# A transformer layer on eight cores: the second heads' scores in front of the turning of the first heads' probabilities

## The chip, the cores and the metric

The kernel runs on one Trainium2 chip, on all eight of its cores. Each of the four batches goes to two cores, which repeat the work up to the last product and then work out half of the columns each. The cores do not talk to one another, so the time of a run is that of its slowest core, in microseconds (us) on the device.

Every core has a tensor engine (PE), a vector engine (DVE), a scalar engine (ACT), a further vector engine (POOL) and the queue that issues the loads (SP). Each of them runs its own list of instructions strictly in order; where one needs another's result it waits on a semaphore, and everything behind it in its list waits as well.

## The reference

A batch is 128 rows of 512 columns. It passes through a cross attention over 2048 context rows, a causal attention, and then six layers, which are about two thirds of the time:

```python
for i in range(DEPTH):                       # DEPTH = 6
    x = attn_layer(shift_tokens(x), Wqkv[i], q_scale[i], k_scale[i], Wo[i]) + x
    x = ffn_layer(shift_tokens(x), ln_g[i], ln_b[i], W1[i], b1[i], W2[i], b2[i]) + x

def attn_layer(x, Wqkv, qs, ksc, Wo):        # 16 heads of 64, 128 rows: one window
    q, k, v = jnp.split(x @ Wqkv, 3, -1)     # then by head
    q = l2norm(q) * qs;  k = l2norm(k) * ksc
    q, k = rotated(q, scale), rotated(k, 1 / scale)
    sim = where(mask, -max, einsum('id,jd->ij', q, k) * 8)   # each head
    out = softmax(sim, -1) @ v
    return out @ Wo
```

The feed-forward part is a layer norm, a product with W1, `a * gelu(gate)`, and a product with W2.

## The kernel before

The change lies in `local_transformer`, in the attention of the six layers. The sixteen heads are worked in two groups of eight, a = 0 (the first heads) and a = 1 (the second heads). The eight heads of a group lie in two halves, g = 0 and g = 1, of four heads each.

The order in which each engine works is written out by hand, as a tuple of steps for each engine: `ATTENTION_PE`, `ATTENTION_ACT`, `ATTENTION_DVE` and `ATTENTION_POOL` (L952 to L975). `run` walks a tuple and calls the function of each step. The same tuples serve all six layers. Nothing else sets the order: there is no planner.

What a group of heads goes through, with the steps' names:

- **scores** (PE, L1761): two masks are written into the two score banks (L1765), then eight products of queries and keys (L1772, two instructions each). A mask for half g of group 1 waits until the exponentials of half g of group 0 have been read out of the bank.
- **max** and **negate** (DVE, L1502 and L1510): the largest score of each row, and its negative times the query's inverse norm.
- **exp** (ACT, L1307): four exponentials a half, each with the sum of its row.
- **invert** and **divide** (DVE, L1516 and L1521): the reciprocal of the sums, and the probabilities times it.
- **turn_probs** (PE, L1777): the probabilities are transposed, four heads into the bank `p{a}a` and four into `p{a}b` (L1781). The first half waits for divide(a, 0), the second for divide(a, 1).
- **probs** (ACT and DVE, L1311 and L1524): both copy one of these banks to SBUF, ACT `p{a}a` and DVE `p{a}b`.
- **values** (PE, L1784): waits for both copies, then writes the mixed values into the banks `m{a}a` and `m{a}b` (L1794).
- **mix** (L1314 and L1527): ACT copies `m{a}a` and DVE copies `m{a}b`.
- **out** (PE, L1803): ("out", a, half) is four products with Wo; the first two need mix(a, 0), the last two mix(a, 1). The step ("out", 0, 1, ("turn_probs", 1)) does turn_probs(1) between its second and its third product.

Between these steps stand others that prepare weights. For most products a weight is used as a rounded high part and a low rest, and these are made here: **high** (ACT, L1329) rounds half a chunk, **low** (DVE, L1539) subtracts. **value_high** and **value_low** do this for the first value weight of the feed-forward part. value_high(0) (ACT, L1346) rounds two of its four pieces, and value_low(0) (DVE, L1554) waits for it, by this line, and subtracts the first piece:

```python
dve.wait_ge(value_high.sem, value_high.at(l - 1, t // 2 + 1))      # L1553
```

In the first layer both return at once, without an instruction. In the other five they run.

The instruction behind several of the copies (L1270 on ACT, L1443 on DVE) stands in a helper, `turned_copy`, so that copies of keys, queries, probabilities and mixed values share a line; the tile tells them apart (`probT` for probs, `straight` for mix).

Of the kernel before, what the change touches and what calls it, by code (L numbers as in the profile page):

```python
# [97 lines left out]
def two_attentions(nc, ctx, tabs, X, OUTER, ring, slot_loaded, ahead, rotary, first_scales, x_dram, ctx_dram, xw, aw):  # L98
# [851 lines left out]


ATTENTION_PE = (("product", "k0"), ("product", "q0"), ("product", "k1"), ("product", "q1", ("turn", 0)), ("scores", 0),  # L952
    ("product", "v0"), ("product", "v1", ("turn", 1)), ("turn_probs", 0), ("scores", 1), ("values", 0), ("out", 0, 0),
    ("out", 0, 1, ("turn_probs", 1)), ("values", 1), ("out", 1, 1), ("out", 1, 0))
FFN_PE = (("gate", 0), ("value", 0), ("gate", 1), ("turn", 0), ("value", 1), ("gate", 2), ("turn", 1), ("value", 2),
    ("out", 0), ("turn", 2), ("out", 1), ("out", 2))
ATTENTION_TURNS = ("q0", "k0", "q1", "k1", "p0a", "p0b", "m0a", "m0b", "p1a", "p1b", "m1a", "m1b")
ATTENTION_ACT = (("rows", 0), ("rows", 1), ("rows", 2), ("queries", 0), ("keys", 0), ("rows", 3), ("high", 0, 10, 0),
    ("high", 0, 10, 1), ("exp", 0, 0), ("exp", 0, 1), ("keys", 1), ("values", 0), ("probs", 0), ("value_high", 0), ("mix", 0, 0),
    ("exp", 1, 0), ("exp", 1, 1), ("values", 1), ("probs", 1), ("high", 0, 11, 0), ("mix", 1, 0), ("value_high", 1), ("high", 0, 11, 1), ("biases",), ("high", 0, 12, 0),  # L960
    ("high", 0, 12, 1), ("high", 0, 13, 0), ("high", 0, 13, 1))
FFN_ACT = (("x_high",), ("high", 1, 0, 0), ("gelu", 0), ("high", 1, 0, 1), ("high", 1, 1, 0), ("high", 1, 1, 1), ("high", 1, 2, 0),
    ("gelu", 1), ("high", 1, 2, 1), ("hidden", 0), ("high", 1, 3, 0), ("high", 1, 3, 1), ("gelu", 2), ("hidden", 1),
# [1 line left out]
ATTENTION_DVE = (("straight", 0), ("sums", 0), ("floor", 0), ("rotate", 0), ("straight", 1), ("sums", 1), ("floor", 1), ("rotate", 1), ("scale", 0),  # L965
    ("straight", 2), ("sums", 2), ("floor", 2), ("rotate", 2), ("straight", 3), ("sums", 3), ("floor", 3), ("max", 0, 0), ("negate", 0, 0),
    ("max", 0, 1), ("negate", 0, 1), ("rotate", 3), ("scale", 1), ("invert", 0, 0), ("divide", 0, 0), ("queries", 1),
    ("invert", 0, 1), ("divide", 0, 1), ("probs", 0), ("value_low", 0), ("max", 1, 0), ("negate", 1, 0), ("max", 1, 1), ("negate", 1, 1),
    ("mix", 0, 1), ("low", 0, 10, 0), ("invert", 1, 0), ("divide", 1, 0), ("invert", 1, 1),
    ("divide", 1, 1), ("value_low", 1), ("probs", 1), ("low", 0, 10, 1), ("mix", 1, 1), ("low", 0, 11, 0), ("biases",))  # L970
FFN_DVE = (("value_low", 3), ("x_low",), ("low", 0, 11, 1), ("low", 0, 12, 0), ("low", 0, 12, 1), ("low", 0, 13, 0), ("low", 0, 13, 1), ("hidden", 0), ("low", 1, 0, 0),
# [1011 lines left out]
```

## Time and profile before

| | |
|---|---|
| runs | 611.28 us median of 3 (606.04 to 611.62) |
| the profiled execution | 608.15 us, span of its slowest core (core 2) 606.4 us |
| spans of cores 0 to 3 | 605.1 to 606.4 us, mean granted clock 0.949 to 0.952 |
| spans of cores 4 to 7 | 584.0 to 590.6 us, mean granted clock 0.990 to 1.000 |
| PE busy | 583.0 us, 96% of the span |
| DVE busy | 427.0 us, 70% |
| ACT busy | 328.2 us, 54% |
| POOL busy | 105.1 us, 17% |
| a layer, from one to the next | about 71 us |

The span runs from the first instruction to the last. The granted clock is the share of TensorE's full 2.4 GHz that it was given. A matmul's end is modelled, so a matmul row's duration overlaps with the next one; the distance from start to start tells what an instruction costs. The same overlap, of about 0.1 us, is seen between rows of ACT and of DVE.

### The profile page before, as it was taken

How to read it: one execution, taken by the hardware profiler on the slowest of the kernel's cores; microseconds unless marked ns; L12 is line 12 of the kernel's file. 1: busy time of each engine (PE TensorE's matmuls, PEld its weight loads, DVE VectorE, ACT ScalarE, POOL GpSimd, SP SyncE). 2: the span in 40 equal slices, each digit the busy share in tenths (PEclk: the TensorE clock that was granted, in tenths of full speed). 3: DMA queues.
4: the chain of work that ended last, by engine and by line, in shares of the span. 5: the costliest groups of instructions: out<-in, count | busy, mean ns of one | idle time of the engine just before them, and what ended most of it. 6: DMA issues, size and time to landing. Idle time of an engine off the chain costs nothing.

```text
span 606.4 us, 10083 instructions; the slowest of 8 cores (584.0 to 606.4 us)
## 1 busy us (share of the span) xinstructions
PE 583.0 (96%) x3877; PEld 445.6 (73%) x3877; DVE 427.0 (70%) x636; ACT 328.2 (54%) x615; POOL 105.1 (17%) x105
## 2 busy tenths in 40 slices
PE   8999989998989999999999999999999999999997
PEld 5766667884857768877688766987688776888766
DVE  4488876767756776588774978758785778759761
ACT  4333245665334757357743786527674587536731
POOL 2310000000006300081001800045000720007010
PEclk9999999998999998899988999899988999889999
DMA  7452036226118998994589845998369954995000
GB/s 210 105 133 70 1 96 183 73 71 183 53 44 235 296 314 267 299 289 127 195 268 316 258 149 196 283 308 257 141 212 315 272 176 145 289 331 181 5 0 10
DMA packets 65850, 111.52 MB, mean 184 GB/s; under 512 B 6202, under 2 KB 18094, under 8 KB 65804
## 3 DMA queue, kind: packets, MB, share of 16 engines
q1 hardware_dynamic: 65804, 110.88, 59.5%
q8 instruction: 32, 0.52, 0.3%
q14 instruction: 14, 0.11, 0.0%
HBM read 110.74 MB, written 0.13 MB: 183 GB/s over the span
## 4 chain that ended last, share of the span: by engine, by line
PE 62%; ACT 5%; DVE 1%; issue 1%; DVEq 0%
PE proj L1663 14%; PE proj L1692 10%; PE proj L1679 10%; PE proj L1693 10%; PE score L1663 5%; ACT prob L1307 4%; PE proj L1652 3%; PE turnb L1758 2%; PE score L1772 1%; PE turnb L1872 1%; PE proj L1704 1%; PE turnb L1794 1%; PE turnb L1781 1%; ACT ring_hi L1346 1%; PE turnb L1833 1%
## 5 line engine op out<-in xcount | busy, mean ns | idle before, releaser
L1539 DVE TENSOR_TENSOR ring_raw_as<-ring_raw,ring_hi 128x1024 fp32r<-128x1024 f32 (+1 forms) x64 | 69.1, 1129 | 1.7 <-ACT ring_hi L1329 1.7
L1413 POOL TENSOR_TENSOR turned_half<-straight,cur_tab 128x512 f32<-128x512 f32 x24 | 33.8, 1410 | 190.2 <-ACT straight L1288 185.6
L1692 PE MATMUL proj<-ring_hi,x_hi 128*128 128x512 f32 x144 | 60.9, 423 | 0.5 <-ACT x_hi L1279 0.5
L1329 ACT CAST ring_hi<-ring_raw 128x1024 fp32r<-128x1024 f32 (+1 forms) x64 | 59.1, 981 | 2.0 <-DMA ring_raw<-in_L_ffn_Wqkv_dram 2.0
L1679 PE MATMUL proj<-ring_hi,x_lo 128*128 128x512 f32 x144 | 56.4, 406 | 0.0
L1539 DVE TENSOR_TENSOR chunk_low<-chunk,ring_hi 128x1024 fp32r<-128x1024 f32 (+1 forms) x44 | 48.8, 1153 | 1.2 <-ACT ring_hi L1329 1.2
L1421 POOL TENSOR_TENSOR rnorm<-ss,minus_half 128x8 f32<-128x8 f32 x24 | 44.5, 1853 | 2.5
L1679 PE MATMUL proj<-ring_hi,normed_lo 128*128 128x512 f32 (+1 forms) x116 | 44.3, 382 | 0.0
L1692 PE MATMUL proj<-ring_hi,normed_hi 128*128 128x512 f32 (+1 forms) x116 | 44.2, 381 | 0.0
L1307 ACT ACTIVATE prob<-score,negmax,rnorm 128x128 f32<-128x128 f32 x96 | 42.4, 462 | 3.3 <-DVE negmax L1510 3.3
L563 DVE TENSOR_REDUCE partmax<-score_a 128x4 f32<-128x2048 f32 x16 | 36.7, 2291 | 8.4 <-PE score_a L783 8.4
L1329 ACT CAST ring_hi<-chunk 128x1024 fp32r<-128x1024 f32 (+1 forms) x44 | 41.8, 1002 | 0.0
L471 ACT ACTIVATE prob_a<-score_a 128x1024 f32<-128x1024 f32 x32 | 31.7, 1025 | 17.0 <-PE score_a L825 16.8
L1693 PE MATMUL proj<-ring_raw_as,x_hi 128*128 128x512 f32 x96 | 38.6, 402 | 0.0
L1692 PEld LDWEIGHTS proj<-ring_hi,x_hi 128*128 128x128 f32 x144 | 28.2, 196 | 10.8 <-ACT x_hi L1279 3.3
L599 DVE TENSOR_TENSOR ring_hi_as<-ring_hi_as,prob_a 128x1024 f32<-128x1024 f32 x24 | 29.3, 1222 | 8.2 <-ACT prob_a L471 7.3
L1596 DVE TENSOR_TENSOR prob<-proj,straight 128x512 f32<-128x512 f32 (+1 forms) x18 | 11.4, 633 | 32.9 <-issue 20.0
L1288 ACT COPY straight<-proj 128x512 f32<-128x512 f32 x24 | 14.1, 586 | 37.6 <-PE proj L1679 37.6
L1679 PEld LDWEIGHTS proj<-ring_hi,x_lo 128*128 128x128 f32 x144 | 27.6, 195 | 5.6
L683 PE MATMUL unit_a<-ring_hi 128*128 128x512 f32 x64 | 27.0, 422 | 0.1
L1463 DVE TENSOR_TENSOR qkv_rows<-straight,cur_tab 128x512 f32<-128x512 f32 x24 | 16.5, 689 | 15.0 <-ACT straight L1288 14.9
L1692 PEld LDWEIGHTS proj<-ring_hi,normed_hi 128*128 128x128 f32 x116 | 24.0, 207 | 4.1 <-issue 1.5
(247 smaller groups left out, 1379.3 us busy)
## 6 DMA issues: line engine op xcount, KB each, us to landing
ring_raw<-in_L_ffn_Wqkv_dram SPq DMA_DIRECT2D x24, 1024.0 KB, 6.6
ring_raw<-in_L_ffn_W_dram SPq DMA_DIRECT2D x18, 1024.0 KB, 8.3
chunk<-in_L_ffn_W_dram SPq DMA_DIRECT2D x16, 1024.0 KB, 7.7
chunk<-in_L_ffn_Wqkv_dram SPq DMA_DIRECT2D x12, 1024.0 KB, 5.6
ring_raw<-in_L_ffn_Wo_dram SPq DMA_DIRECT2D x6, 1024.0 KB, 7.5
chunk<-in_L_ffn_Wo_dram SPq DMA_DIRECT2D x6, 1024.0 KB, 8.3
ring_raw<-in_L_ffn_W_dram SPq DMA_DIRECT2D x8, 684.0 KB, 6.4
chunk<-in_L_ffn_W_dram SPq DMA_DIRECT2D x4, 684.0 KB, 5.6
```

The source lines that it names most:

```text
L471: nc.scalar.activation(probT[:, n % 4], score[:, at:at + 2], ACT.Exp).then_inc(p_ready, 1)
L563: nc.vector.tensor_reduce(partmax[:, g, :, c], score[:], AX.X, ALU.max).then_inc(partmax_ready, 1)
L599: nc.vector.tensor_tensor(out, before, probT[:, n % 4], ALU.add).then_inc(added_ready, 1)
L1307: ins = nc.scalar.activation(prob[:, a, n], score[:, n], ACT.Exp, bias=negmax[:, a, n:n + 1], scale=rnorm[:, 2 * a + 1, h:h + 1], accum_ou ...
L1329: nc.scalar.copy(high_slot(g)[at], raw[g % SLOTS][at]).then_inc(chunk_high.sem, 1)
L1413: nc.gpsimd.tensor_tensor(turned_half[:, r % 2].rearrange("p (h d) -> p h d", h=HALF), straight[:, r % 2].rearrange("p (h d) -> p h d", h= ...
L1421: nc.gpsimd.tensor_tensor(rnorm[:, r], ss[:, r], minus_half[:], ALU.pow).then_inc(rnorm_ready.sem, 1)
L1539: nc.vector.tensor_tensor(low_part[g % SLOTS][at], raw[g % SLOTS][at], high_slot(g)[at].bitcast(F32), ALU.subtract).then_inc(chunk_low.sem, 1)
L1663: ins = nc.tensor.matmul(dst, lhs(t)[r], raw[g % SLOTS][r, t, cols], start=first and t == 0, stop=last and t == count - 1)
L1679: ins = nc.tensor.matmul(dst, lo_lhs[:, k], hi[:, k, 0:n], start=False, stop=k == 3)
L1692: nc.tensor.matmul(dst, hi_lhs[:, t], hi[:, t, 0:n], start=first and t == 0, stop=False)
L1693: nc.tensor.matmul(dst, hi_lhs[:, t], lo[:, t, 0:n], start=False, stop=False)
```

## The change

In PE's order scores(1) stands in front of turn_probs(0) instead of behind it. In ACT's order exp(1, 0) moves in front of mix(0, 0), and value_high(0) goes behind exp(1, 1). In DVE's order max(1, 0) and negate(1, 0) move in front of probs(0), and value_low(0), which stood right behind probs(0), goes behind negate(1, 1) and in front of mix(0, 1). Nothing is added or taken away, and no function changes.

```diff
 ATTENTION_PE = (...
-    ("product", "v0"), ("product", "v1", ("turn", 1)), ("turn_probs", 0), ("scores", 1), ("values", 0), ("out", 0, 0),
+    ("product", "v0"), ("product", "v1", ("turn", 1)), ("scores", 1), ("turn_probs", 0), ("values", 0), ("out", 0, 0),
     ("out", 0, 1, ("turn_probs", 1)), ("values", 1), ("out", 1, 1), ("out", 1, 0))
 ATTENTION_ACT = (...
-    ("high", 0, 10, 1), ("exp", 0, 0), ("exp", 0, 1), ("keys", 1), ("values", 0), ("probs", 0), ("value_high", 0), ("mix", 0, 0),
-    ("exp", 1, 0), ("exp", 1, 1), ("values", 1), ("probs", 1), ("high", 0, 11, 0), ("mix", 1, 0), ...
+    ("high", 0, 10, 1), ("exp", 0, 0), ("exp", 0, 1), ("keys", 1), ("values", 0), ("probs", 0), ("exp", 1, 0), ("mix", 0, 0), ("exp", 1, 1), ("value_high", 0), ("values", 1), ("probs", 1), ("high", 0, 11, 0), ("mix", 1, 0), ...
 ATTENTION_DVE = (...
-    ("invert", 0, 1), ("divide", 0, 1), ("probs", 0), ("value_low", 0), ("max", 1, 0), ("negate", 1, 0), ("max", 1, 1), ("negate", 1, 1),
+    ("invert", 0, 1), ("divide", 0, 1), ("max", 1, 0), ("negate", 1, 0), ("probs", 0), ("max", 1, 1), ("negate", 1, 1), ("value_low", 0),
     ("mix", 0, 1), ("low", 0, 10, 0), ("invert", 1, 0), ("divide", 1, 0), ("invert", 1, 1),
```

## Rows read from the trace of the kernel before

**Rows 1.** Waits of PE, over the whole span: us in total, times, longest.
```profile
PE turnb L1781 <- ACT probT L1270: 5.3, 6, 0.9
```

**Rows 2.** Timeline of PE, third layer: start, us, line, out<-in, idle before.
```profile
348.34 1.04 PE L1781 MATMUL turnb<-ident,prob 128*128 128x128 f32 x8
349.21 0.60 PE L1765 MATMUL score<-mask,ident 128*128 128x512 bf16 x2
349.74 1.16 PE L1772 MATMUL score<-keysT,qT 64*128 64x128 f32 x16
350.83 1.09 PE L1794 MATMUL turnb<-probT,qkv_rows 128*64 128x128 f32 x16
352.05 3.16 PE L1663 MATMUL proj<-ring_raw,straight 128*128 128x256 f32 x12
355.25 0.63 PE L1781 MATMUL turnb<-ident,prob 128*128 128x128 f32 x4
356.77 0.63 PE L1781 MATMUL turnb<-ident,prob 128*128 128x128 f32 x4 [0.89 <-ACT probT L1270]
```

**Rows 3.** Timeline of ACT, the same stretch of the third layer.
```profile
348.98 0.59 ACT L1270 COPY probT<-turnb 128x512 f32<-128x512 f32 x1 [0.69 <-PE turnb L1781]
349.46 1.05 ACT L1346 CAST ring_hi<-chunk 128x1024 fp32r<-128x1024 f32 x1
351.54 0.37 ACT L1270 COPY straight<-turnb 128x256 f32<-128x256 f32 x1 [1.03 <-PE turnb L1794]
352.06 0.46 ACT L1307 ACTIVATE prob<-score,negmax,rnorm 128x128 f32<-128x128 f32 x1 [0.16 <-DVE negmax L1510]
...
355.56 0.61 ACT L1300 COPY qkv_rows<-proj 128x512 f32<-128x512 f32 x1
```

**Rows 4.** Timeline of DVE, the same stretch of the third layer.
```profile
349.42 0.69 DVE L1443 COPY probT<-turnb 128x512 f32<-128x512 f32 x1 [1.15 <-PE turnb L1781]
350.54 0.69 DVE L1554 TENSOR_TENSOR chunk_low<-chunk,ring_hi 128x512 fp32r<-128x512 f32 x1 [0.43 <-ACT ring_hi L1346]
351.15 0.68 DVE L1502 TENSOR_REDUCE rowmax<-score 128x4 f32<-128x512 f32 x1
...
352.75 0.42 DVE L1443 COPY straight<-turnb 128x256 f32<-128x256 f32 x1
353.08 1.21 DVE L1539 TENSOR_TENSOR chunk_low<-chunk,ring_hi 128x1024 fp32r<-128x1024 f32 x1
354.21 0.17 DVE L1516 RECIPROCAL rsums<-psums 128x4 f32<-128x4 f32 x1
354.42 0.69 DVE L1521 TENSOR_TENSOR prob<-prob,rsums 128x512 f32<-128x512 f32 x1
...
355.94 0.69 DVE L1521 TENSOR_TENSOR prob<-prob,rsums 128x512 f32<-128x512 f32 x1
```

**Rows 5.** Line L1554 over the span: idle before it, us and times, by releaser.
```profile
  ACT ring_hi L1346: 2.2, 5
```

**Rows 6.** Timeline of PE on core 2, between the two attentions.
```profile
145.67 2.07 PE L865 MATMUL unit_a<-ring_hi_as,xnT 128*128 128x512 f32 x2 [1.41 <-DVE xnT L612]
...
152.64 1.96 PE L894 MATMUL score_a<-xnT,down 128*64 128x128 f32 x16 [0.24 <-ACT xnT L483]
```

**Rows 7.** Timeline of PE on core 3, the same two places.
```profile
144.72 1.12 PE L865 MATMUL unit_a<-ring_hi_as,xnT 128*128 128x512 f32 x2 [1.41 <-DVE xnT L612]
...
149.42 0.66 PE L689 MATMUL unit_a<-ident,xn_a 128*128 128x128 f32 x4 [0.55 <-DVE xn_a L528]
...
150.75 1.96 PE L894 MATMUL score_a<-xnT,down 128*64 128x128 f32 x16 [0.24 <-ACT xnT L483]
```

**Rows 8.** Stretches of core 2: us; busy of PE, PEld, DVE, ACT, POOL; PEclk; DMA.
```profile
146.00:148.00 2.00, 2.00 (x4) 0.51 (x4) 0.15 (x1) 0.32 (x1) 0.00 (x0) 0.50 0.85 173
...
356.00:360.00 4.00, 3.10 (x27) 2.44 (x28) 3.64 (x6) 2.62 (x5) 0.00 (x0) 1.00 0.01 3
...
376.00:380.00 4.00, 4.00 (x19) 3.36 (x18) 3.22 (x3) 2.84 (x4) 0.00 (x0) 0.81 0.94 287
```

More of the change, by code:

```diff
@@ L958 @@
 ATTENTION_ACT = (("rows", 0), ("rows", 1), ("rows", 2), ("queries", 0), ("keys", 0), ("rows", 3), ("high", 0, 10, 0),
-    ("high", 0, 10, 1), ("exp", 0, 0), ("exp", 0, 1), ("keys", 1), ("values", 0), ("probs", 0), ("value_high", 0), ("mix", 0, 0),
-    ("exp", 1, 0), ("exp", 1, 1), ("values", 1), ("probs", 1), ("high", 0, 11, 0), ("mix", 1, 0), ("value_high", 1), ("high", 0, 11, 1), ("biases",), ("high", 0, 12, 0),
+    ("high", 0, 10, 1), ("exp", 0, 0), ("exp", 0, 1), ("keys", 1), ("values", 0), ("probs", 0), ("exp", 1, 0), ("mix", 0, 0), ("exp", 1, 1), ("value_high", 0), ("values", 1), ("probs", 1), ("high", 0, 11, 0), ("mix", 1, 0), ("value_high", 1), ("high", 0, 11, 1), ("biases",), ("high", 0, 12, 0),
     ("high", 0, 12, 1), ("high", 0, 13, 0), ("high", 0, 13, 1))
```

## The prediction

> **What bounds the kernel now.** I read the page first: PE is busy for 96% of the slowest core's span, and the chain that ended last runs through PE for most of its way. So only two things can move the time: the gaps of PE, and its clock. The view of waits then shows which gap of PE in the six layers is worth a look: one before the turning of probabilities, 5.3 us in six times [rows 1]. The timeline of PE places it [rows 2]: in turn_probs(1), between the first half at 355.25 and the second at 356.77, PE is idle for 0.89 us. The row names ACT's copy of the first half as the releaser, but the code makes the second half wait for divide(1, 1). DVE ends that at 355.94 + 0.69 = 356.63 [rows 4], and PE starts 0.14 us later. I take 0.14 us as the time from a copy's or a division's end to PE's start. Followed back, the stop hangs on the eight exponentials from 352.06 to 355.56 [rows 3], on max(1, 0) at 351.15, and on the scores, which PE begins at 349.21. The other places where the chain touches this stretch are covered: values(0) at 350.83 follows the scores at once, since both copies of the first probabilities (348.98 and 349.42) run beside the scores.
>
> So the present order has a double use: scores(1) hides the copies that values(0) needs.
>
> **The change, step by step, third layer.** I set the start of the moved pair at 348.34, PE's start on turn_probs(0) now, and carry distances over from the rows.
>
> PE, scores first. They take 350.83 - 349.21 = 1.62 us, start to start. They start at 348.34 instead of 349.21, 0.87 us earlier, and end at about 350.03 (349.74 + 1.16 - 0.87). Their masks wait for the first heads' exponentials, which are over by then (ACT has already gone on to later copies). turn_probs(0) starts at 349.96 and takes 0.87 us, so PE is at values(0) at 350.83, as before. But its two copies are no longer done. ACT's copy starts 0.64 us after the turning begins (348.98 - 348.34), at 350.60; DVE's 1.08 us after (349.42 - 348.34), at 351.04, and it ends at 351.73. values(0) starts at 351.87: **a new stop of 1.04 us**.
>
> The exponentials. max(1, 0) starts at about 350.07 instead of 351.15, and exp(1, 0) could follow it by 352.06 - 351.15 = 0.91 us, at 350.98. ACT comes to it at 351.08, 0.48 us after the start of its copy (349.46 - 348.98). Four exponentials take half of 355.56 - 352.06, 1.75 us, up to 352.83. mix(0, 0) needs `m0a`, 351.54 - 350.83 = 0.71 us after values(0) starts, at 352.58, so it is ACT's order that holds it: 352.83 to 353.20. PE ends values(0) 1.22 us after its start, at 353.09, and waits until 353.3: 0.2 us. exp(1, 1) then runs to about 354.90.
>
> The step that decides. DVE has copied the probabilities by 351.73 and done max(1, 1) and negate(1, 1) by about 352.5. Next in its list now stands value_low(0), and this waits for value_high(0), which ACT reaches only behind exp(1, 1), at 354.90. Before, ACT rounded at 349.46 and DVE subtracted at 350.54, 1.08 us later, idle for 0.43 us in front of it; the same pair of waits occurs five times, 2.2 us in all [rows 5], once in each layer but the first. With the new order value_low(0) starts at 354.90 + 1.08 = 355.98. Behind it in DVE's list is mix(0, 1), 0.61 us later (351.15 - 350.54), from 356.59 to 357.01. PE needs that copy for the third product of out(0, 0). It has started that step at 353.3 and finished two products in 1.05 us (a sixth of 3.16 us each), at 354.35. It goes on at 357.15: **a stop of 2.8 us**.
>
> The rest of the way. PE does two products and two more, 2.1 us, and is at turn_probs(1) at 359.25. DVE begins low at 356.59 + 0.33 = 356.92, invert(1, 0) 1.13 us later at 358.05, divide(1, 0) at 358.26 to 358.95, so the first half is ready. invert(1, 1) follows at 358.87 and divide(1, 1) runs from 359.08 to 359.77. PE starts the second half at 359.91 instead of 356.77: **3.14 us late**. The exponentials themselves are no longer what is late; their results lie waiting for DVE. Behind this point each engine keeps its order, and the distances to it stay: value_low(1), probs(1), values(1), ACT's high and mix(1, 0) all move with it. The stop of 0.89 us is used up within the 3.14 us; 0.2 us of it is left in front of the second half.
>
> In the first layer value_high and value_low issue nothing. There mix(0, 1) runs at about 353.2 on the same scale, out(0, 0) starts at 353.3 and goes through, and the second half starts behind the first at about 356.95, 0.2 us late. What the head start gives is paid back by the stop before values(0).
>
> The loads, the queue of SP and POOL have no step in this stretch that moves; loads wait for PE's chunks and shift with them. Moving instructions within a list adds none, so no engine has more to do. The layer norm behind the attention waits for PE's last products and moves as a whole; I see no slack there that would take the delay up.
>
> Sum at an unchanged clock: 5 x 3.14 + 0.2 = 15.9 us.
>
> **The clock.** The stops may cost more than their length. In front of L865 PE stood idle for 1.41 us on both cores 2 and 3 [rows 6, 7]. On core 2 the granted clock was 0.50 right behind it, the level of 1.2 GHz [rows 8]. From the start of L865 to that of L894 core 2 took 152.64 - 145.67 = 6.97 us and core 3 150.75 - 144.72 = 6.03 us, with 0.55 us of idling in front of L689 included on core 3 alone: a fall costs 0.94 + 0.55 = 1.5 us of PE's time. The present stop of 0.89 us leaves the clock at 1.00 (356 to 360, rows 8). The new gaps are 1.04, 0.2 and 2.8 us within 6.3 us, far nearer to the place that fell than to the one that did not, and above it. The bounds are no fall, 0 us, and a fall in each of five layers, 5 x 1.5 = 7.5 us. I take three falls on the slowest core, less the 0.2 us that the last wait hides: 3 x 1.3 = 3.9 us.
>
> The Trainium skill, "TensorE: Matmul & The Clock Gate", "What's actually happening", says that the throttled state is the default and that activity releases it. By that rule alone a gap like this one would be answered by half clock in every layer, and the sum would be 15.9 + 5 x 1.3 = 22.4 us; the rows of core 3 show that a shorter gap may pass unpunished.
>
> Sum with the clock: 15.9 + 3.9 = 19.8 us. On the profiled execution of 608.15 us that is 628.0 us. The median of the runs shown is 611.28, and the same addition gives 631.1 us, which I forecast; it does not depend on which execution one starts from.
>
> **The rivals.**
>
> *The block without falls.* The gap is 2.8 us but the clock holds. 611.3 + 15.9 = 627 us. For it: core 3 held through 1.41 us. Chance 0.2, against 0.55 for the forecast.
>
> *The die's clock gives part back.* In dense stretches core 2 was granted 0.81 (376 to 380, rows 8), and the cores of its die took 14.5 to 22.4 us longer than those at about 1.00. If five stretches of some 10 us escaped that level because the load is broken up, each would save 10 x 0.19 = 1.9 us, 9.5 us in all: 622 us. Against it: in the stretch concerned the clock is 1.00 already, and the dense stretches behind it are as dense as before. The Trainium skill, same page, "Seeing it yourself", says that a limiter takes a whole die to 13/16 when three of its cores run dense matmuls, for as long as the load lasts; by that rule a gap would lift it only while it lasts. Chance 0.13.
>
> *Only an exchange.* If value_high(0) does not hold mix(0, 1), as when ACT reached it early, all six layers behave like the first: 6 x 0.2 = 1.2 us, 612.5 us. Against it speaks the plain order of the two lists. Chance 0.06.
>
> *The head start counts.* The second heads' chain starts 0.87 us earlier in six layers, and the gap of 0.89 us in turn_probs(1) closes: 6 x 0.87 = 5.2 us, 606.1 us, faster. It decides if both mix copies are done before PE needs them and the copies before values(0) cost nothing. But values(0) has no other work in front of it, so the 1.04 us stand. Chance 0.04.
>
> A further 0.02 goes to a wait that I have not seen, beyond the range. That the change does not alter the order is excluded by the tuples.
>
> **How the numbers follow.** 631 us is the forecast. The range has to hold the two cases with the block and that with relief: from 622 less 4 for the spread of the runs shown (606.04 to 611.62), 618, to 611.6 + 15.9 + 7.5 = 635, plus 4 for a higher price of the falls: 639. Left out are the exchange, the gain and the unseen, 0.12, and some of the tails. About 1% is what a measurement of this kernel can tell from no change. Slower by over 1% holds the first three cases and the unseen, 0.90. The exchange and half of the gain lie within 1%, 0.08; faster by more, 0.02.
>
> **What would show it.** In the profile after: PE's gap before L1794 of about 1 us; a gap of 2 to 3 us inside L1663 of out(0, 0), released by DVE's L1443, in five layers and not in the first; DVE idle for about 3.4 us before L1554, released by ACT's L1346; the scores 0.87 us earlier against the last product; and granted clocks of 0.50 behind some of the gaps. I am wrong if DVE's wait before L1554 stays near 0.4 us, if PE's total gap does not grow, or if the time comes out below 618 us although the gap is there.

## The result and the profile after

The changed kernel took 625.55 us (median of four, 624.28 to 662.32) and the kernel before 608.66 us beside it (603.45 to 611.62). The ratio is 1.0352, with a 95% interval of 1.0327 to 1.0377: the change makes the kernel 3.5% slower. The profiled execution took 625.30 us. Some executions, of every kernel here, are disturbed and take up to 13% longer, so the ratios go by the others alone, and four experiments that have too few of these are told by their profiled execution, which was not disturbed, beside the undisturbed ones of the kernel before on the same chip (588.75 to 591.39 us in the first series).

The lines of the changed file are one lower than before: scores is at L1764 and L1771, turn_probs at L1780, values at L1793, out at L1662, value_low at L1553, value_high at L1345.

PE's waits in the layers, on the slowest core (us in total, times, longest), are where [rows 1] had the one line of 5.3 us:

```profile
PE proj L1662 <- DVE straight L1442: 12.9, 5, 2.6
PE turnb L1793 <- DVE probT L1442: 5.3, 6, 0.9
...
PE proj L1662 <- ACT straight L1269: 2.3, 6, 0.4
...
PE turnb L1780 <- DVE prob L1520: 0.2, 1, 0.2
```

The stop in turn_probs(1) has all but gone, from 5.3 to 0.2 us. In its place stand three: before values(0) 5.3 us in six layers, before out(0, 0) 2.3 us in six, and inside out(0, 0) 12.9 us in five. The third layer on PE, as in [rows 2]:

```profile
349.71 0.60 PE L1764 MATMUL score<-mask,ident 128*128 128x512 bf16 x2
350.24 1.16 PE L1771 MATMUL score<-keysT,qT 64*128 64x128 f32 x16
351.33 1.09 PE L1780 MATMUL turnb<-ident,prob 128*128 128x128 f32 x8
353.30 1.09 PE L1793 MATMUL turnb<-probT,qkv_rows 128*64 128x128 f32 x16 [0.88 <-DVE probT L1442]
354.79 1.10 PE L1662 MATMUL proj<-ring_raw,straight 128*128 128x256 f32 x4 [0.39 <-ACT straight L1269]
358.46 2.98 PE L1662 MATMUL proj<-ring_raw,straight 128*128 128x256 f32 x8 [2.57 <-DVE straight L1442]
361.23 1.78 PE L1780 MATMUL turnb<-ident,prob 128*128 128x128 f32 x8
...
363.88 1.09 PE L1793 MATMUL turnb<-probT,qkv_rows 128*64 128x128 f32 x16
```

From the start of the moved pair to values(1) it is now 363.88 - 349.71 = 14.17 us; it was 358.27 - 348.34 = 9.93 us. Who holds the third product of out(0, 0) is read on DVE and ACT (the same stretch):

```profile
352.47 0.69 DVE L1442 COPY probT<-turnb 128x512 f32<-128x512 f32 x1
353.07 0.68 DVE L1501 TENSOR_REDUCE rowmax<-score 128x4 f32<-128x512 f32 x1
353.79 0.16 DVE L1509 SCALAR_TENSOR_TENSOR negmax<-rowmax,rnorm 128x4 f32<-128x4 f32 x1
357.38 0.69 DVE L1553 TENSOR_TENSOR chunk_low<-chunk,ring_hi 128x512 fp32r<-128x512 f32 x1 [3.43 <-ACT ring_hi L1345]
357.99 0.42 DVE L1442 COPY straight<-turnb 128x256 f32<-128x256 f32 x1
...
360.47 0.69 DVE L1520 TENSOR_TENSOR prob<-prob,rsums 128x512 f32<-128x512 f32 x1
```

```profile
356.17 0.25 ACT L1306 ACTIVATION_READ_ACCUMULATOR prob<-score,negmax,rnorm 128x1 f32 x1
356.26 1.09 ACT L1345 CAST ring_hi<-chunk 128x1024 fp32r<-128x1024 f32 x1
```

DVE has done negate(1, 1) by 353.95 and stands idle for 3.43 us in front of value_low(0), which waits for a rounding that ACT starts only behind its last exponential. The 0.42 us copy behind it is all that PE needs. Over the five layers this idle time is 17.1 us, where [rows 5] had 2.2. In the first layer, without value_high(0) and value_low(0), PE goes through (core 0, which had its full clock there):

```profile
204.13 0.61 PE L1764 MATMUL score<-mask,ident 128*128 128x512 bf16 x2
...
207.73 1.09 PE L1793 MATMUL turnb<-probT,qkv_rows 128*64 128x128 f32 x16 [0.88 <-DVE probT L1442]
209.22 2.83 PE L1662 MATMUL proj<-ring_raw,straight 128*128 128x256 f32 x12 [0.39 <-ACT straight L1269]
...
213.79 1.09 PE L1793 MATMUL turnb<-probT,qkv_rows 128*64 128x128 f32 x16
```

That is 213.79 - 204.13 = 9.66 us from the scores to values(1), no more than the 9.93 of a later layer before.

The clock tells the rest (the slowest core, core 3). Stretches of the third layer (busy of PE, PEld, DVE, ACT, POOL, then the granted clock), against the 1.00 of [rows 8]:

```profile
352.00:356.00 4.00, 2.62 (x24) 1.75 (x22) 1.74 (x5) 3.97 (x17) 0.00 (x0) 1.00 0.69 256
356.00:360.00 4.00, 1.54 (x6) 1.29 (x7) 2.58 (x5) 1.83 (x4) 0.00 (x0) 0.91 0.00 0
360.00:364.00 4.00, 3.99 (x18) 3.19 (x18) 2.69 (x6) 1.53 (x2) 0.00 (x0) 0.66 0.00 0
```

In the first two stretches PE works for 2.62 and 1.54 us of four. The mean of 0.91 in the second and of 0.66 in the third show a fall to the level of 1.2 GHz that begins near the end of the second, when PE has just become busy again (358.46), and lasts through most of the third.

### The profile page after: what moved, and what is told of

It is laid out like the page before. It is cut to its first block, busy times and chain, and to the rows that moved or that the text cites. A ratio compares the mean times of both kernels' runs of the same rounds, so it can differ in the third digit from the quotient of the medians.

```text
span 623.4 us, 10083 instructions; the slowest of 8 cores (616.8 to 623.4 us)
## 1 busy us (share of the span) xinstructions
PE 585.0 (94%) x3877; PEld 447.8 (72%) x3877; DVE 426.1 (68%) x636; ACT 327.3 (53%) x615; POOL 105.8 (17%) x105
## 4 chain that ended last, share of the span: by engine, by line
PE 64%; ACT 5%; DVE 1%; issue 0%; DVEq 0%
PE proj L1662 16%; PE proj L1691 10%; PE proj L1692 9%; PE proj L1678 9%; PE score L1662 4%; ACT prob L1306 3%; PE proj L1651 2%; PE score L1771 2%; PE turnb L1780 2%; PE turnb L1757 2%; PE proj L1703 1%; PE turnb L1871 1%; PE turnb L1793 1%; PE score L1764 1%; PE turnb L1832 1%; ACT ring_hi L1345 1%
## 5 line engine op out<-in xcount | busy, mean ns | idle before, releaser
L1691 PE MATMUL proj<-ring_hi,normed_hi 128*128 128x512 f32 (+1 forms) x116 | 42.4, 366 | 0.0
L1678 PE MATMUL proj<-ring_hi,normed_lo 128*128 128x512 f32 (+1 forms) x116 | 42.3, 365 | 0.0
L1662 PE MATMUL proj<-chunk,straight 128*128 128x256 f32 x96 | 28.1, 437 | 9.3 <-DVE straight L1442 7.7
L1662 PE MATMUL proj<-ring_raw,straight 128*128 128x256 f32 x96 | 26.8, 424 | 6.7 <-DVE straight L1442 5.1
L1662 PEld LDWEIGHTS proj<-chunk,straight 128*128 128x128 f32 x96 | 20.1, 220 | 14.5 <-DVE straight L1442 8.9
```

The source lines that it names most:

```text
L1662: ins = nc.tensor.matmul(dst, lhs(t)[r], raw[g % SLOTS][r, t, cols], start=first and t == 0, stop=last and t == count - 1)
L1678: ins = nc.tensor.matmul(dst, lo_lhs[:, k], hi[:, k, 0:n], start=False, stop=k == 3)
L1691: nc.tensor.matmul(dst, hi_lhs[:, t], hi[:, t, 0:n], start=first and t == 0, stop=False)
```

## The experiments

They are told in the order of the question they answer, not in that in which they ran.

### Is it the place of value_low(0)?

**The pair alone.** The kernel before, with nothing but the pair of value_high(0) and value_low(0) moved.

```diff
 ATTENTION_ACT: ("probs", 0),
-    ("value_high", 0), ("mix", 0, 0), ("exp", 1, 0), ("exp", 1, 1), ("values", 1),
+    ("mix", 0, 0), ("exp", 1, 0), ("exp", 1, 1), ("value_high", 0), ("values", 1),
 ATTENTION_DVE: ("probs", 0),
-    ("value_low", 0), ("max", 1, 0), ("negate", 1, 0), ("max", 1, 1), ("negate", 1, 1), ("mix", 0, 1),
+    ("max", 1, 0), ("negate", 1, 0), ("max", 1, 1), ("negate", 1, 1), ("value_low", 0), ("mix", 0, 1),
```

> The kernel before, with only value_high(0) moved behind exp(1, 1) on ACT and value_low(0) moved behind negate(1, 1) on DVE. PE's order, and the order of scores, turning, probs and mix, stay as before. My theory (the pair is the whole loss): mix(0, 1) is 0.46 us later still than in the changed kernel, since the exponentials start later: 5 x 3.6 = 18 us plus 4 to 5 us of clock, 18 to 23 us over the kernel before. Rival (scores in front of the turning are needed for the loss): within 3 us of the kernel before.

Measured: ratio 1.0475 (1.0425 to 1.0525), some 28 us. PE's waits:

```profile
PE proj L1663 <- DVE straight L1443: 21.9, 5, 4.4
```

The same gap, 4.4 us long: PE comes to it without having stopped before values(0), and mix(0, 1) on DVE starts 8.95 us after turn_probs(0) (third layer, 355.45 - 346.50), where in the changed kernel it starts 357.99 - 349.71 = 8.28 us after the scores. So moving value_high(0) and value_low(0) makes the whole loss and more by itself; the swap of PE's steps is not needed for it. The size was above the 18 to 23 us that I expected. The stops are 21.9 us for 12.9, and in the profile every core spends 20 us and more of the layers at half clock.

**One step later.** The changed kernel with value_low(0) behind mix(0, 1).

```diff
-    ("max", 1, 1), ("negate", 1, 1), ("value_low", 0), ("mix", 0, 1), ("low", 0, 10, 0),
+    ("max", 1, 1), ("negate", 1, 1), ("mix", 0, 1), ("value_low", 0), ("low", 0, 10, 0),
```

> The changed kernel with value_low(0) one step later, behind mix(0, 1) instead of in front of it. DVE still waits there for value_high(0), so the block only moves: mix(0, 1) is in time, but invert(1, 0) and both divisions stand behind value_low(0) and low(0, 10, 0). My theory (any step of DVE that waits for value_high(0) in front of the second divisions holds PE): PE's stop leaves L1662 and comes back in turn_probs(1), whose second half is about 2.8 us later than in the kernel before, in five layers: 5 x 2.8 + 0.2 = 14 us, plus up to 4 us of clock, 14 to 18 us over the kernel before. Rival (mix(0, 1) alone is what value_low must not hold): within 2 us of the kernel before.

Measured: 611.50 us in the profiled execution, 20 to 23 us over the kernel before on that chip. PE's waits:

```profile
PE turnb L1780 <- DVE prob L1520: 13.0, 6, 2.6
PE turnb L1793 <- DVE probT L1442: 5.3, 6, 0.9
```

The block moved from out(0, 0) to turn_probs(1), at the same 2.6 us. The rival, that only mix(0, 1) is in danger, is out. The second half of turn_probs(1) starts 11.3 us after the scores where [rows 2] have 356.77 - 348.34 = 8.43 us from turn_probs(0), some 2.9 us late, as expected; but all eight cores fell to half clock in four or five layers, which is why the time is above my 14 to 18 us.

**Behind the divisions.**

```diff
-    ("max", 1, 1), ("negate", 1, 1), ("value_low", 0), ("mix", 0, 1), ("low", 0, 10, 0), ("invert", 1, 0), ...
-    ("divide", 1, 1), ("value_low", 1), ("probs", 1), ...
+    ("max", 1, 1), ("negate", 1, 1), ("mix", 0, 1), ("low", 0, 10, 0), ("invert", 1, 0), ...
+    ("divide", 1, 1), ("value_low", 0), ("value_low", 1), ("probs", 1), ...
```

> The changed kernel with value_low(0) behind divide(1, 1), everything else as in the change. My theory: the block is gone. What is left is the exchange of the stop before the second half of turn_probs(1), 0.9 us, for a stop of 1.04 us before values(0) and 0.2 us before out(0, 0), six times: 0 to 2 us over the kernel before, no granted clock of 0.50 in the layers. Rival (the scores in front cost more than their exchange, by copies or by the clock): 4 us or more over the kernel before. Rival (the head start counts): 4 to 5 us under it.

Measured: ratio 0.9993 (0.9972 to 1.0015), no difference. With this one step of DVE elsewhere the 3.5% are gone. PE's waits in the layers:

```profile
PE turnb L1793 <- DVE probT L1442: 6.2, 11, 0.9
...
PE proj L1662 <- ACT straight L1269: 2.4, 6, 0.4
```

Six of the eleven waits are those before values(0); the other five, of 0.2 us, stand before values(1), since probs(1) now comes behind two steps of value_low. So scores in front of the turning is an even exchange: 0.88 us before values(0), 0.39 before out(0, 0) and 0.2 before values(1), for the 0.89 us of turn_probs(1) and 0.5 us that had hidden in the products of out, which take 2.66 us for six in this kernel where [rows 2] have 355.25 - 352.05 = 3.20. From the first of PE's two swapped steps to values(1) the third layer takes 346.52 - 336.65 = 9.87 us here (core 0) and 346.00 - 336.04 = 9.96 us in the kernel before on a core at full clock (core 5). Both rivals are out, the gain of 4 to 5 us as well as the further cost.

**PE's order of before, the rest as changed.**

```diff
-    ("scores", 1), ("turn_probs", 0), ("values", 0)
+    ("turn_probs", 0), ("scores", 1), ("values", 0)
```

> The changed kernel with PE's order of before (turning in front of the scores), DVE's and ACT's orders as changed. My theory (the loss is in DVE's and ACT's orders; PE's swap takes some of it back): values(0) waits for DVE's copy behind max(1, 0), about 1.8 us instead of 0.9, and the block is as long as before, so 20 us over the kernel before at full clock and some 5 more with the falls. Rival (the swap of PE's own two steps is the loss): within 3 us of the kernel before.

Measured: 618.10 us in the profiled execution, beside 589.86 and 590.20 for the kernel before: 28 us over it, where some 25 were expected. PE's waits:

```profile
PE proj L1662 <- DVE straight L1442: 11.7, 5, 2.6
PE turnb L1793 <- DVE probT L1442: 10.0, 6, 1.7
```

The block stays, and the stop before values(0) has doubled, since DVE now takes max(1, 0) first and PE's scores are later. DVE's order fits only the swapped PE; the swap itself is no part of the loss.

### What does the clock cost?

**The gap filled.** The changed kernel, with spare matmuls where PE waits for mix(0, 1). They write into a bank that out(0, 1) overwrites.

```diff
                     if t == 2:
+                        if (a, half) == (0, 0) and l:
+                            pe.wait_ge(v_ready.sem, v_ready.at(l, 1))
+                            keep_clock(out_bank(l, 1), 11)
                         run(amid, do)
```

> The changed kernel with eleven spare matmuls of 512 columns (some 0.22 us each, 2.4 us) in the gap of out(0, 0), in the five layers that have it; their result is overwritten. The waits are the same, only PE is busy in them. If the falls to half clock cost what I took, 3 to 4 falls of 1.3 us each, this is 4 to 5 us faster than the changed kernel, so 11 to 13 us over the kernel before. If the falls cost more, as their length of 6.8 us in three layers of the slowest core suggests, 8 to 10 us faster. If the spare work brings the die's 0.81 back, or if the clock is worth nothing here, the same time as the changed kernel, 16 to 18 us over the kernel before.

Measured: ratio 1.0279 (1.0245 to 1.0312), 16.4 us. No core fell to half clock in the layers. The third layer on core 0:

```profile
340.29 0.61 PE L1764 MATMUL score<-mask,ident 128*128 128x512 bf16 x2
...
346.32 2.54 PE L1651 MATMUL proj<-mask,ident 128*128 128x512 bf16 x11
349.05 1.99 PE L1662 MATMUL proj<-ring_raw,straight 128*128 128x256 f32 x8 [0.20 <-DVE straight L1442]
...
351.90 0.63 PE L1780 MATMUL turnb<-ident,prob 128*128 128x128 f32 x4 [0.18 <-DVE prob L1520]
```

At an even clock the second half of turn_probs(1) starts 351.90 - 340.29 = 11.61 us after the pair instead of 8.43 [rows 2]: 3.18 us late, five times 15.9 us. The waits are the whole of these 16 us; making PE busy in them takes none away. The expectation was missed here: it set 11 to 13 us over the kernel before if the falls had a price, and 16.4 is its figure for a clock that is worth nothing. It had started from the 17 us between the medians of the first result, which was too low a start. So the price of the falls has to be read beside the changed kernel on the same chip.

**The changed and the filled kernel on one chip.**

> The changed kernel itself, beside the same with its gap filled, for the price of the clock alone. In its first profile cores 0 and 3 fell to 0.50 in four of the five layers with the gap, for 3.4 us once and for 6.8 us three times. By 1.3 us a fall of 3.4 us: 5 us over the kernel with the filled gap where four falls are short, up to 9 us where three are long. If a granted clock of 0.81 is what the stops give back, this differs between a run with such stretches and one without; without them I expect 16 + 5 = 21 us over the kernel before.

> The changed kernel with eleven spare matmuls in the gap of each of the five layers, again, now beside the changed kernel on the same chip. No fall to 0.50 in the layers, 16 us over the kernel before, 5 us or more under the changed kernel. If the clock had no price: the same time as the changed kernel.

Measured, profiled executions: 612.66 us changed, 607.04 us with the gap filled, the kernel before at 588.98 to 590.78. Spans and clocks, first the changed kernel, then the filled one:

```profile
core 5: 605.6 us, clock 0.986
...
die 0 (median of its cores): 606.7 us, clock 0.986
die 1 (median of its cores): 606.8 us, clock 0.986
```

```profile
core 5: 600.0 us, clock 1.000
...
die 0 (median of its cores): 601.8 us, clock 0.998
die 1 (median of its cores): 601.5 us, clock 1.000
```

By the times the falls cost 5.6 us, by the dies' medians 5 us. Core 5 fell five times, once in each layer with the gap, and took 5.6 us longer: 1.1 us a fall. These are single executions of each kernel; a further one of the changed kernel took 613.60 us, and the filled one had taken 604.64 to 607.01 us in its first series. Against the kernel before, the filled one is 16 to 18 us slower here and the changed one 22 to 24.

### Can the head start be made to pay?

**Scores cut in two.** The kernel of *behind the divisions*, with half of the scores on either side of the turning.

```diff
-    ("scores", 1), ("turn_probs", 0), ("values", 0)
+    ("scores", 1, 0), ("turn_probs", 0), ("scores", 1, 1), ("values", 0)
...
-            def scores(a):
-                for g in range(2):
+            def scores(a, *halves):
+                halves = halves or (0, 1)
+                for g in halves:
...
-                    for g in range(2):
+                    for g in halves:
```

> value_low(0) behind divide(1, 1), and scores(1) cut in two: half 0, then turn_probs(0), then half 1. So half 0 gets its head start and half 1 hides the copies before values(0). By the rows of the third layer: exp(1, 0) about 1.8 us earlier than before, the stop before values(0) 0.2 us instead of 1.04, 0.25 us before out(0, 0), none before turn_probs(1): 0.4 us a layer under the kernel before, 2.6 us in all (0.4%). Rival: the eight products of the scores run the two halves side by side in the array, and cut apart they take 0.4 us a layer more, which eats it: the same time as the kernel before.

Measured: ratio 1.0004 (0.9982 to 1.0026). The stops before values(0) and in out are gone as expected, but the products cost what they saved (this file is one line longer up to turn_probs and values):

```profile
339.56 0.39 PE L1765 MATMUL score<-mask,ident 128*128 128x512 bf16 x1
339.88 1.16 PE L1772 MATMUL score<-keysT,qT 64*128 64x128 f32 x8
340.97 1.09 PE L1781 MATMUL turnb<-ident,prob 128*128 128x128 f32 x8
341.90 0.38 PE L1765 MATMUL score<-mask,ident 128*128 128x512 bf16 x1
342.21 1.16 PE L1772 MATMUL score<-keysT,qT 64*128 64x128 f32 x8
343.29 1.09 PE L1794 MATMUL turnb<-probT,qkv_rows 128*64 128x128 f32 x16
```

Eight instructions take 340.97 - 339.88 = 1.09 us, as sixteen did when the halves were interleaved. The two halves use different 64 rows of the array and had run side by side. Cut apart, scores and masks take 1.41 + 1.39 = 2.80 us instead of 1.62, 1.2 us a layer more and not the 0.4 us that I had set. The rival held, and its price was higher.

**value_low(0) moved in the kernel before.** From in front of max(1, 0) to behind divide(1, 0), nothing else.

> The kernel before with value_low(0) alone moved, behind divide(1, 0), where DVE idles for 0.61 us. max(1, 0) then starts at once on the scores, 0.2 us earlier, and the exponentials and turn_probs(1) with it, in five layers: 1.0 us less (0.2%). Rival: DVE is late for divide(1, 1) by what value_low takes there, and the time stays within 0.1%.

Measured: ratio 1.0002 (0.9988 to 1.0016), no difference; the expected 1.0 us, a ratio of 0.9983, lies just outside the interval. The trace says why. In the third layer the second half of turn_probs(1) starts 348.17 - 340.81 = 7.36 us after the scores, where [rows 2] have 356.77 - 349.21 = 7.56. But in the kernel before a core that kept its full clock (core 5) does it in the same time:

```profile
337.14 0.59 PE L1765 MATMUL score<-mask,ident 128*128 128x512 bf16 x2
...
344.49 0.63 PE L1781 MATMUL turnb<-ident,prob 128*128 128x128 f32 x4 [0.89 <-ACT probT L1270]
```

That is 7.35 us. There turn_probs(0) takes 337.14 - 336.04 = 1.10 us instead of 0.87, as its second half waits for divide(0, 1), the scores come that much later, and value_low(0) no longer holds max(1, 0): the 0.2 us are there already. The 0.2 us exist on cores like that of [rows 2], whose products ahead of the pair ran at a granted clock of 0.84 to 0.89 (334 to 342 us); at full clock there was nothing to gain. The rival's number came true, but not its reason: divide(1, 1) starts 347.33 - 340.81 = 6.52 us after the scores, and 343.65 - 337.14 = 6.51 us on core 5 before.

**Scores and turning inside the product v1.** The kernel of *behind the divisions* again; the pair now stands in front of the last piece of v1, so that three matmuls of v1 fall into the stop before values(0).

```diff
                     elif t == 2:
                         run(amid, do)
+                    elif t == 3 and name == "v1":
+                        run((("scores", 1), ("turn_probs", 0)), do)
...
-    ("scores", 1), ("turn_probs", 0), ("values", 0)
+    ("values", 0)
```

> The kernel of the second experiment (the change, with value_low(0) behind divide(1, 1)), with scores(1) and turn_probs(0) done between the third and the fourth piece of the product v1 instead of behind it. So the last three matmuls of v1, 0.69 us, stand in front of values(0), where PE had stopped for 0.88 us. By the rows: the stop before values(0) about 0.3 us, 0.2 to 0.4 us before out(0, 0), none in turn_probs(1), 0.4 to 0.5 us a layer under the kernel before: 2 to 3 us in all, ratio 0.995 to 0.997. Rival (the scores then wait for the copies of k1, which ACT ends just before): the gain is eaten, ratio 1.000.

> The kernel with scores(1) and turn_probs(0) inside the product v1, again, since its interval reached from 0.991 to 0.999. If the 0.5 us a layer that its timeline shows are real, the ratio is 0.995 to 0.996 again, with an interval below 1; if it was the spread of the runs, it is 0.999 to 1.001.

Measured: ratio 0.9951 (0.9908 to 0.9994), and on the second occasion 0.9961 (0.9945 to 0.9976), 587.65 us beside 590.13. PE on core 0, third layer (this file is two lines longer behind the product), and PE's waits for DVE's copies on that core:

```profile
334.80 0.67 PE L1766 MATMUL score<-mask,ident 128*128 128x512 bf16 x2
335.64 1.16 PE L1773 MATMUL score<-keysT,qT 64*128 64x128 f32 x16 [0.17 <-ACT keysT L1269]
336.73 1.09 PE L1782 MATMUL turnb<-ident,prob 128*128 128x128 f32 x8
337.58 0.47 PE L1691 MATMUL proj<-ring_hi,x_hi 128*128 128x512 f32 x1
```

```profile
PE turnb L1795 <- DVE probT L1442: 2.1, 11, 0.2
```

The copies run beside work that PE has to do anyway, and the stop before values(0) is 0.18 us instead of 0.88. The rival shows too, but small: the scores wait for ACT's copy of the keys, 0.17 us in this layer and 1.0 us in all six. This version is 0.4% faster than the kernel before: the head start pays once something stands where the scores had stood.

## Why the prediction was right

The time of 625.55 us lies in the range of 618 to 639, on the side forecast. Against the kernel before, the forecast was 19.8 us more; measured were 16.9 us between the medians, and 3.5% of about 604 us, 21 us, by the ratio. The forecast of 631.1 us is 5.5 us too high because it started from a median of 611.28 us; from the 604 us of the ratio the same addition gives 624. The prediction held that the sum does not depend on which execution one starts from, and in this it was wrong. That the addition of 19.8 us came so near to 21 is in part luck: the waits and the falls, measured apart, are 16.4 and 5.6 us, 22 together, and the term for the falls was too small.

Point by point, in us from the start of the scores, third layer:

| step | forecast | measured |
|---|---|---|
| turn_probs(0) starts | 1.62 | 1.62 |
| values(0) starts | 3.53 | 3.59 |
| out(0, 0) starts | 4.96 | 5.08 |
| value_low(0) starts | 7.64 | 7.67 |
| mix(0, 1) starts | 8.25 | 8.28 |
| third product of out(0, 0) starts | 8.81 | 8.75 |
| turn_probs(1), second half, full clock | 11.57 | 11.61 (gap filled) |

**The block** was placed, caused and sized as the lists said; the experiments with the pair alone and with value_low(0) behind the divisions show it to be necessary and enough. DVE's idle time in front of it was forecast as about 3.4 us and is 3.43. It shows in five layers and not in the first. For the 15.9 us at even clock the filled gap measured 16.4.

**The exchange** was right in kind: 1.04 and 0.2 us of new stops were forecast, 0.88 and 0.39 are in the trace. The net cost of 0.2 us a layer is not there: the ratio without the block is 0.9993, and in the first layer a core at full clock takes 9.66 us with the change, where the kernel before took 213.47 - 203.74 = 9.73 us.

**The clock** was the term that was mis-sized. I took three falls at 1.3 us, 3.9 us. The slowest core of the profiled execution fell in four layers, three of the times for 6.8 us. Its stretch from the scores to values(1) took 290.30 - 277.19 = 13.11 us in the second layer, where its clock held, 14.17 us in the third, with a fall of 3.4 us, and 15.20 to 15.38 us in the last three: 1.1 us for the short fall, 2.1 to 2.3 us for a long one, 7.7 us in all. With the changed and the filled kernel on one chip every core fell in four or five layers. One short fall cost 1.1 us, less than I took, and the sum was 5.6 us: too few falls, each at too high a price. The row from which I took the count, a place where one core fell and another did not, was a weaker case than this gap, as I had said, but I did not go on to count four or five. The rule of the Trainium skill, "TensorE: Matmul & The Clock Gate", "What's actually happening", that activity releases a throttled default, would have led to 5 x 1.3 = 6.5 us. The 5.6 us measured lie nearer to it than to my 3.9, but the traces do not show a fall in every layer: with PE's order of before, cores 5 and 6 had the same gaps and fell in two of the five.

**The rival of the die's clock** (0.81 given back) is not shown. In the profiled executions cores 0 to 3 did spend less time at that level than before, 106 us against 154, but cores 4 and 5 spent 113 us there against none, for the same change. In ten of the eleven profiles of the experiments this level is absent; one of them is of the changed kernel, and there the change cost some 23 us, where it had cost 21. On the slowest core of the first result the waits and the falls add up to 16 + 7.7 = 24 us, 3 more than the 21 of the ratio. But the level differs from one execution of a kernel to the next, so these profiles cannot tell whether the change gave a few us back; that stays open. Nor does the level come for the whole die, as the rule quoted for this rival has it: in the profile before, cores 4 and 5 had none of it and cores 6 and 7 had 30.3 us, and the measurement decides.

**The rival on the other side**, the gain from the head start, fell for the reason given: values(0) had nothing in front of it. The last experiment shows that the mechanism is real when that is mended; there the gain is 2.5 us, about half of the 5.2 us that I had priced for it.

## What to carry to other kernels

A step that waits holds all that is behind it in its engine's list. When a step is moved behind a late event on one engine, look for its partner on the others, and for the shortest copy that stands behind the partner: here a copy of 0.42 us, for which PE waited 2.6 us. Moving the partner by one place only moved the stop; it has to go behind everything that the critical engine needs. And before two steps are swapped, ask what the first one was hiding: the swap became a gain only when other work was put in its place.

## What the runs showed of the hardware

- The granted clock fell to 0.50 although no stop was longer than 2.57 us: in the two stretches up to the fall PE had been busy for 2.62 and 1.54 us of four. The falls came for 3.4 us or for 6.8 us. The same stop did not always bring one: the slowest core of the changed kernel kept its clock in the second layer. Spare matmuls of 2.5 us in the gap kept the clock at full in all five layers on all eight cores.
- The level of 0.81 can come for a pair of cores, not only for a whole die. In the first run with the scores inside v1 the cores of one die read:

```profile
core 6: 584.1 us, clock 1.000
core 7: 583.0 us, clock 1.000
```

  while cores 4 and 5 of the same die had 0.949 and took 598.8 and 599.8 us.
- Products that use only 64 rows of the array cost half when two of different rows alternate: 16 instructions in 1.09 us, and 8 of one half in the same 1.09 us.
